# Layer 1 of a CIN tower: the 16 leftover product rows as one stacked, rounded matmul

**Trace summary.** One profiled execution on the slowest core, in us unless ns is written; L12 is line 12 of the kernel. 1 busy time (PEld: TensorE's weight loads), 2 busy tenths in 40 slices (PEclk: granted clock), 3 DMA queues, 4 the chain that ended last, 5 costly groups with the idle time before them and its releaser, 6 DMA issues.

```text
span 983.2 us, 18069 instructions
## 1 busy us (share of the span) xinstructions
PE 914.3 (93%) x3596; PEld 663.1 (67%) x3596; DVE 761.8 (77%) x2350; ACT 637.4 (65%) x2188; POOL 756.9 (77%) x421
## 2 busy tenths in 40 slices
PE   0059999999999999999999999999999999999998
PEld 0027777777777777777677777777777767777763
DVE  3026988988888888888878888888988788888880
ACT  2006767676777767677677767677777767676761
POOL 6777877677788888988988888988876767677760
PEclk9999999999999999999999999999999999999998
DMA  5032111111111111212211111222111111111000
GB/s 173 12 96 55 40 42 45 52 51 51 53 45 41 42 41 46 54 53 53 53 50 40 40 42 43 53 53 53 51 51 37 39 34 42 51 51 51 1 1 0
DMA packets 34293, 46.20 MB, mean 47 GB/s; under 512 B 11329, under 2 KB 14145, under 8 KB 34146
## 3 DMA queue, kind: packets, MB, share of 16 engines
q1 hardware_dynamic: 30178, 43.89, 16.1%
q0 software_dynamic: 4096, 2.11, 1.4%
HBM read 6.10 MB, written 0.00 MB: 6 GB/s over the span
## 4 chain that ended last, share of the span: by engine, by line
PE 85%; DVE 6%; issue 3%; POOL 3%; SPq 1%; DMA 1%; DVEq 0%; ACT 0%; POOLq 0%
PE bank L644 22%; PE bank L646 22%; PE bank L645 22%; PE acc L631 14%; POOL rows L294 3%; DVE acc_v L525 3%; PE bank L622 2%; DVE z L488 1%; SPq L272 1%; PE bank L701 1%; PE bank L696 1%; DMA rolled<-x_rep 0%; PE acc L670 0%; PE bank L691 0%; DVE sum_v L241 0%
## 5 line engine op out<-in xcount | busy, mean ns | idle before, releaser
L322 POOL TENSOR_TENSOR acc_p<-acc_p,terms 128x1024 f32<-128x1024 f32 x223 | 550.4, 2468 | 154.2 <-ACT terms L436 151.2
L525 DVE SCALAR_TENSOR_TENSOR acc_v<-bank,scale,acc_v 128x128 f32<-128x128 f32 x1984 | 534.7, 340 | 134.0 <-PE bank L646 133.6
L436 ACT ACTIVATE terms<-bank,scale 128x128 f32<-128x128 f32 x1792 | 486.6, 382 | 204.5 <-PE bank L646 204.5
L644 PE MATMUL bank<-w_hi,cur_hi 128*128 128x512 f32 x1024 | 471.6, 461 | 2.9 <-DVE acc_v L525 2.8
L646 PE MATMUL bank<-w_hi,cur_lo 128*128 128x512 f32 x1024 | 406.8, 397 | 0.0
L645 PE MATMUL bank<-w_lo,cur_hi 128*128 128x512 f32 x1024 | 405.8, 396 | 0.0
L644 PEld LDWEIGHTS bank<-w_hi,cur_hi 128*128 128x128 f32 x1024 | 193.7, 189 | 86.4 <-DVE acc_v L525 38.7
L645 PEld LDWEIGHTS bank<-w_lo,cur_hi 128*128 128x128 f32 x1024 | 194.4, 190 | 76.1 <-issue 37.3
L646 PEld LDWEIGHTS bank<-w_hi,cur_lo 128*128 128x128 f32 x1024 | 193.7, 189 | 46.5
L631 PE MATMUL acc<-z,w 128*128 128x512 f32 x320 | 172.3, 621 | 16.1 <-DVE z L488 11.5
L488 DVE TENSOR_TENSOR z<-rolled,x_rep 128x512 f32<-128x512 f32 x160 | 138.4, 865 | 45.2 <-DMA rolled<-x_rep 43.2
(11 more groups left out here) (42 smaller groups left out, 185.6 us busy)
## 6 DMA issues: line engine op xcount, KB each, us to landing
rolled<-x_rep SPq DMA_DIRECT2D x512, 64.0 KB, 2.0
rolled<-x_rep SPq DMA_DIRECT2D x32, 192.0 KB, 2.5
w<-in_w SPq DMA_DIRECT2D x1, 2048.0 KB, 10.0
rows<-in_tbl,ids_sb POOLq DMA_INDIRECT x64, 2.5
w_top_sb<-in_w_top SPq DMA_DIRECT2D x2, 512.0 KB, 8.1
next_rows<-in_tbl,next_ids POOLq DMA_INDIRECT x64, 2.5
w<-in_w_forth SPq DMA_DIRECT2D x1, 320.0 KB, 3.2
w_back<-in_w_back SPq DMA_DIRECT2D x1, 320.0 KB, 3.5
```

The lines of the kernel that those rows point to most:

```text
L322: nc.gpsimd.tensor_tensor(acc4_p[:, par], acc4_p[:, par], terms[:, place], ALU.add).then_inc(s_added_p, 1)
L436: last = nc.scalar.activation(dest[:, c, hh], bank[:, N2 * hh:N2 * (hh + 1)], ACT.Copy, scale=scale[:, par, h, d:d + 1])
L525: nc.vector.scalar_tensor_tensor(out=total, in0=src, scalar=x_h, in1=total, op0=ALU.mult, op1=ALU.add).then_inc(s_added_v, 1)
L644: nc.tensor.matmul(bank[:], hi, w2_hi[:, g], start=True, stop=False)
```

**Timings so far.**

- time, median of 3 runs: 983.12 us (982.19 to 985.49)
- profiled execution: 985.05 us, span 983.2 us
- granted TensorE clock, mean: 0.993
- PE busy: 914.3 us (93%)
- PEld busy: 663.1 us (67%)
- DVE busy: 761.8 us (77%)
- ACT busy: 637.4 us (65%)
- POOL busy: 756.9 us (77%)
- chain that ended last: PE 85%, DVE 6%, issue 3%, POOL 3%
- L631 PE, fp32 K-tiles of layer 1, two passes each: x320, 172.3 us
- L488 DVE, products of layer 1: x160, 138.4 us

**Task.**

```python
# e: [512 batch, 32 fields, 32 dims], gathered from 32 tables
# filter_0: [1, 32*32, 128], filter_1: [1, 32*128, 128]
def _cin_forward(inputs, filters):
    x0 = inputs
    prev = inputs
    outs = []
    for W in filters:
        z = jnp.einsum('bhd,bmd->bhmd', x0, prev)
        b, h, m, d = z.shape
        z = z.reshape(b, h * m, d)
        cur = jnp.einsum('bpd,pn->bnd', z, W[0])
        cur = jax.nn.relu(cur)
        prev = cur
        outs.append(cur)
    result = jnp.concatenate(outs, axis=1)
    return jnp.sum(result, axis=-1)
# then: concat with dense_ctx [512, 16], two dense layers with bias and relu
# (272 -> 512 -> 256), and y = h @ W_top3
```

**Modification.** The leftover rows become K-tile 0 and come first. The rotation by 16 is brought to 96 partitions, so that the same products stand three times. `w_few` holds, on its three groups of 32 rows, the rounded weights, the same again, and the weights' rest; `few` holds the rounded products, the products' rest, and the rounded products. One rounded matmul over 96 rows then gives hi x w_hi + lo x w_hi + hi x w_lo. ScalarE makes the rounded copy (step 15), VectorE subtracts it for the rest (step 16), and the matmul stands at step 18, ahead of the first full K-tile; before, the first K-tile stood at step 16. The four full K-tiles stay fp32. `w_few` is made once at the start.

```diff
 PER_STEP = HG * ED
 UNITS = G * PER_STEP
 J = 5
+FEW = 3 * F
 EARLY = 26
 GATHER_TILES = 8
 K1T = 3
...
 X_T = 8
 X_REP = 9
 PRODUCT = [14, 16, 18, 20, 22]
-LAYER1 = [16, 18, 20, 22, 24]
+FEW_HI = 15
+FEW_LO = 16
+LAYER1 = [18, 18, 20, 22, 24]
 CUR1_HI = 27
 CUR1_LO = 28
 SUM1 = 30
...
         x_rep = sb("x_rep", [P, COLS])
         rolled = sb("rolled", [P, J, COLS])
         z1 = sb("z1", [P, J, COLS])
+        few = sb("few", [FEW, COLS], F32R)
+        w_few = sb("w_few", [FEW, N1], F32R)
         cur1_hi = sb("cur1_hi", [P, 2, COLS], F32R)
         cur1_lo = sb("cur1_lo", [P, 2, COLS], F32R)
         sum1 = sb("sum1", [P, BLOCKS, COLS])
...
             def shift(tile):
 
                 sp.wait_ge(s_x_rep, tile + 1)
-                for j in range(J - 1):
+                if due(tile):
+                    sp.wait_ge(s_z1, J * (tile - 1) + 1)
+                sp.dma_start(rolled[0:FEW, 0], x_rep[F // 2:F // 2 + FEW]).then_inc(
+                    s_rolled[0], 16)
+                for j in range(1, J):
                     if due(tile):
                         sp.wait_ge(s_z1, J * (tile - 1) + j + 1)
                     for q in range(Q):
-                        k = Q * j + q
+                        k = Q * (j - 1) + q
                         sp.dma_start(rolled[F * q:F * (q + 1), j], x_rep[k:k + F]).then_inc(
                             s_rolled[j], 16)
-
-                if due(tile):
-                    sp.wait_ge(s_z1, J * tile)
-                sp.dma_start(rolled[0:3 * F, J - 1], x_rep[F // 2:F // 2 + 3 * F]).then_inc(
-                    s_rolled[J - 1], 16)
 
             shift(0)
             with sp.Fori(1, NT) as tile:
...
             for g in range(0, G, 2):
                 nc.scalar.activation(w2_hi[:, g:g + 2], w2[:, g:g + 2], ACT.Copy).then_inc(
                     s_w2_hi, 1)
+            act.wait_ge(s_w1, 1)
+            nc.scalar.activation(w_few[:], w1[0:FEW, 0], ACT.Copy).then_inc(s_w_few_hi, 1)
 
             def stage(tile, pair, p):
 
...
                     act.wait_ge(s_z1, J * tile)
                 nc.scalar.activation(x_rep[:], bank_of(par, X_T, "x_t")[:],
                                      ACT.Copy).then_inc(s_x_rep, 1)
+
+            def few_hi(tile):
+
+                act.wait_ge(s_z1, J * tile + 1)
+                if due(tile):
+                    act.wait_ge(s_l1, J * (tile - 1) + 1)
+                nc.scalar.activation(few[:], z1[0:FEW, 0], ACT.Copy).then_inc(s_few_hi, 1)
 
             def relu_hi(tile, par):
                 act.wait_ge(s_l1, J * (tile + 1))
...
                             copy_scale(tile, its_pair, par)
                         for tile, _, par in layer1_work(pair, p, s, X_REP):
                             copy_x(tile, par)
+                        for tile, _, _ in layer1_work(pair, p, s, FEW_HI):
+                            few_hi(tile)
                         for tile, _, par in layer1_work(pair, p, s, CUR1_HI):
                             relu_hi(tile, par)
                         if live(2 * pair + p) and s % WAYS == 1:
...
         def _(dve):
             for total in (sum1, sum2_v, sum2_p):
                 nc.vector.memset(total[:], 0.0).then_inc(s_zeroed, 1)
-            nc.vector.memset(rolled[3 * F:, J - 1], 0.0).then_inc(s_zeroed, 1)
             dve.wait_ge(s_w1_in, 32)
             nc.vector.tensor_tensor(w1[:], w1[:], w1_back[:], ALU.add).then_inc(s_w1, 1)
             for n, g in enumerate(range(0, G, 2)):
...
                 nc.vector.tensor_tensor(w2_lo[:, g:g + 2], w2[:, g:g + 2],
                                         w2_hi[:, g:g + 2].bitcast(F32), ALU.subtract).then_inc(
                                             s_w2_lo, 1)
-            dve.wait_ge(s_zeroed, 4)
+            dve.wait_ge(s_w_few_hi, 1)
+            nc.vector.tensor_tensor(w_few[2 * F:FEW], w1[2 * F:FEW, 0],
+                                    w_few[2 * F:FEW].bitcast(F32), ALU.subtract).then_inc(
+                                        s_w_few, 1)
+            dve.wait_ge(s_zeroed, 3)
 
             def product1(tile, j):
-                dve.wait_ge(s_rolled[j], 16 * (Q if j < J - 1 else 1) * (tile + 1))
+                dve.wait_ge(s_rolled[j], 16 * (Q if j else 1) * (tile + 1))
 
                 if due(tile):
-                    dve.wait_ge(s_l1, J * (tile - 1) + j + 1)
-                nc.vector.tensor_tensor(z1[:, j], rolled[:, j], x_rep[:], ALU.mult).then_inc(
-                    s_z1, 1)
+                    if j:
+                        dve.wait_ge(s_l1, J * (tile - 1) + j + 1)
+                    else:
+                        dve.wait_ge(s_few_hi, tile)
+                rows = slice(0, P if j else FEW)
+                nc.vector.tensor_tensor(z1[rows, j], rolled[rows, j], x_rep[rows],
+                                        ALU.mult).then_inc(s_z1, 1)
+
+            def few_lo(tile):
+
+                dve.wait_ge(s_few_hi, tile + 1)
+                part = few[F:2 * F]
+                nc.vector.tensor_tensor(part, z1[F:2 * F, 0], part.bitcast(F32),
+                                        ALU.subtract).then_inc(s_few, 1)
 
             def relu_lo(tile, par):
 
...
                         for j in range(J):
                             for u, _, _ in layer1_work(pair, p, s, PRODUCT[j]):
                                 product1(u, j)
+                        for u, _, _ in layer1_work(pair, p, s, FEW_LO):
+                            few_lo(u)
                         for u, _, par in layer1_work(pair, p, s, CUR1_LO):
                             relu_lo(u, par)
                         for u, its_pair, _ in layer1_work(pair, p, s, SUM1):
...
         @block.tensor
         def _(pe):
             pe.wait_ge(s_ident, 16)
-            pe.wait_ge(s_w1, 1)
+            pe.wait_ge(s_w_few, 1)
             pe.wait_ge(s_w2_lo, G // 2)
 
             def bank_free(tile, p, s, use):
...
 
             def layer1(tile, j):
 
+                if j == 0:
+                    pe.wait_ge(s_few, tile + 1)
+                    if due(tile):
+                        pe.wait_ge(s_sum1, tile)
+                    nc.tensor.matmul(acc1[:], w_few[:], few[:], start=True, stop=False).then_inc(
+                        s_l1, 1)
+                    return
                 pe.wait_ge(s_z1, J * tile + j + 1)
-                if j == 0 and due(tile):
-                    pe.wait_ge(s_sum1, tile)
-                nc.tensor.matmul(acc1[:], w1[:, j], z1[:, j], start=j == 0,
+                nc.tensor.matmul(acc1[:], w1[:, j], z1[:, j], start=False,
                                  stop=j == J - 1).then_inc(s_l1, 1)
 
             def mix(tile, par, s):
...
     for p in range(P):
         q, i = divmod(p, F)
         for j in range(J):
-            k = Q * j + q if j < J - 1 else F // 2
-            if j == J - 1 and p >= F // 2:
+            k = Q * (j - 1) + q if j else F // 2
+            if j == 0 and (q == 3 or i >= F // 2):
                 continue
             m = (i + k) % F
             forth[p, j] = i * F + m
```

More of the change, by code:

```diff
@@ L174, in tower @@
         s_w1 = sem("s_w1")
+        s_w_few_hi = sem("s_w_few_hi")
+        s_w_few = sem("s_w_few")
         s_zeroed = sem("s_zeroed")
@@ L183, in tower @@
         s_z1 = sem("s_z1")
+        s_few_hi = sem("s_few_hi")
+        s_few = sem("s_few")
         s_l1 = sem("s_l1")
```

**Outcome.** The kernel now needs 10.9% more time.

The changed kernel takes 1092.81 us (median; 1088.83 to 1093.87), against 982.68 us for the kernel before in the same comparison: ratio 1.109, 95% interval 1.105 to 1.113. That is 110 us slower, where 13 us were forecast. The profiled execution of the changed kernel has a span of 1090.6 us.

What follows compares the result with a forecast made beforehand. TensorE was taken to bound the steady state; per tile -0.85 + 0.23 + 1.05, about +0.45 us, times 30 gives +13 us, so 996 us, range 983 to 1004.

Steps and rivals of the forecast that it cites:

- What bounds the kernel: In the steady state TensorE never rests: busy 27.00 of 27.00 us at full granted clock, VectorE 22.77, ScalarE 19.25.
- The fp32 K-tile replaced by one rounded matmul, -0.62 us a tile: On TensorE, a K-tile of about 0.85 us gives way to a 0.23 us matmul: -18.6 us in all by itself.
- The place: VectorE has next to no gap at the subtraction; TensorE waits 0.9 to 1.1 us at step 18's stacked matmul.
- The size of the subtraction, 0.68 us: VectorE's added subtraction of 512 columns was taken to resemble the cur_lo row, 0.68 us.
- The first two tiles: The first two of 32 tiles run before the steady state and should change little; no size given.

**Why the prediction was wrong.**

The forecast was 996 us, 13 above the kernel before, and the changed kernel took 1092.8. The main cause: VectorE's new subtraction, which forms the rest of the 16 leftover rows, reads both its inputs from SBUF, and in the steady state it stood still until GpSimd's running sum had ended, so that it took about 2.7 us in place of the forecast's 0.68. TensorE waited 2.4 to 2.96 us for it in each of 30 tiles, and after each of these waits ran for some microseconds at half clock. The shares, in the steady part (first to last scaling of a tile's first bank, 31 tiles' length), which went from 855.1 to 972.3 us:

| what | how it is seen | us |
|---|---|---|
| fp32 K-tile replaced by the rounded matmul, ScalarE's copy added | with the subtraction left out the part takes 832.9 | -22.2 |
| wait for the subtraction | with TensorE's wait filled by ten matmuls, 917.4 (TensorE's 30 waits in the changed kernel's trace add up to 82) | +84.5 |
| half clock after the wait | the rest, to 972.3 | +54.9 |
| start and end, outside the steady part | the two traces | -9.8 |

- **What bounds the kernel**: the forecast said TensorE, which never rests in the steady state. Nearly right before the change: TensorE was busy for 278.25 of 280 us, but in five tiles it waited 0.87 to 0.89 us for a product that GpSimd's sum had held to 2.6 us. After the change VectorE makes TensorE rest once in each tile.
- **The fp32 K-tile replaced by one rounded matmul, -0.62 us a tile**: right. With the subtraction left out the kernel took 954.1 us against 984.5 for the kernel before, and the steady part shrank by 0.7 us a tile, a little more than forecast.
- **The place**: right. It was foreseen that VectorE has no slack where the subtraction stands, that TensorE would arrive there about 0.85 us earlier and wait at the stacked matmul. With the subtraction at 0.68 us (one input moved to PSUM) TensorE's wait was 0.92 us, within the 0.9 to 1.1 that was forecast.
- **The size of the subtraction, 0.68 us: the step that failed.** It was taken from the subtraction for cur_lo, which has the same length but reads one input from PSUM. In the kernel before, that one took 676 to 692 ns in all 32 tiles, though GpSimd ran a sum during part of 31 of them. The products, with two inputs in SBUF, ranged from 671 to 2779 ns there, and that spread was the warning. The subtraction took 2600 ns on average in the changed kernel. With one input moved to PSUM, at the same place and size, it took 684 ns and the kernel 1003.1 us. With the order of the subtraction and the product ahead of it swapped, the subtraction took 977 ns on average and the product 2.73 us. The swapped run and the kernel before also show that neither the 32 rows, nor the rounded output, nor writing over an input makes an instruction slow. No run takes GpSimd's sums away; that they are what holds VectorE rests on the ends: in every trace a held instruction of 512 columns ended 0.54 to 0.56 us after GpSimd's, and a held one of 256 columns 0.28 to 0.29 us after. The Trainium skill, page "SBUF — State Buffer", section "SBUF: two separate sides", states that VectorE, when both inputs are in SBUF, and GpSimd share a port pair that one of them holds for its whole instruction while the other is blocked. The traces agree: what VectorE still has to do after GpSimd's end goes with its own columns (0.55 us for 512, 0.28 for 256), as if it began only then, and not with the length of GpSimd's sum.
- **Why the product ahead of it seldom paid this before the change**: GpSimd runs two sums in a row at this point, in the changed kernel 0.08 to 0.7 us apart. The product (at 505.89 us in the changed kernel, 516.83 before) starts in the first, gets through at its end in 1.0 us, and the second sum begins. Whatever VectorE instruction with two SBUF inputs comes next meets the whole second sum. Before, the scalings of the PSUM banks followed, which read one input from PSUM and took 329 to 354 ns in all tiles. In five tiles the product itself began about 0.3 us after the start of a sum and took 2.6 us, and TensorE waited for it.
- **The clock, left out of the forecast**: the second missing term, 54.9 us. The granted clock fell from 1.00 to 0.93 in the steady stretch from 120 to 400 us. After a wait of 2.96 us it was 0.50, and the matmuls of 512 columns started 0.42 us apart in place of 0.23. With the wait filled by ten useless matmuls each tile, the mean clock was 0.998 and the kernel was 52 us faster. The Trainium skill, page "TensorE: Matmul & The Clock Gate", section "Wait — 56ns, not 53.3ns?", gives 426.7 ns from start to start for 512 columns at 1.2 GHz, and the trace agrees (0.426 on average over seven such matmuls in another tile); the 215.7 ns that it gives at 2.4 GHz is a little less than the 0.234 us measured here, which is what counts for this kernel.
- **The first two tiles: "should change little" was wrong, in the kernel's favour.** Before, the first K-tile of tile 1 stood ahead of tile 0's mixing in TensorE's queue and waited 4.62 us until 70.59. Moved two steps later, it lets the mixing of layer 2 begin at 63.75 in place of 71.65 us, and the steady part 6.9 us earlier. The end was 2.9 us shorter. Its cause was not tested, but the granted clock in the last 23 us was 0.85 before and 1.00 after, which would fit. Together this gave 9.8 us.
- **Had the subtraction taken 0.68 us**, the forecast of 996 us would have been near the 1003.1 us measured with one input in PSUM, but in part by chance: there the later products were held by GpSimd as well (mean 1248 ns for 752) and TensorE waited 10.5 us for them, while the gain at the start worked the other way.

**What to carry to other kernels.**

Price a VectorE instruction by a row with its inputs in the same memories (SBUF and SBUF, or PSUM and SBUF), not by one of equal length; and where GpSimd is busy, lay GpSimd's timeline beside VectorE's at the very place of the new instruction, since the hold appears inside the duration of VectorE's instruction and not as idle time. A minimum and a maximum that lie a factor of four apart for one form (671 and 2779 ns here) are the sign. The waits of 2.4 to 2.96 us on an otherwise busy TensorE were paid one and two thirds times here, 84.5 us as waits and 54.9 us at half clock; where such a wait can't be removed, filling it with work is worth trying.

**What the runs showed of the hardware.**

- A VectorE product or subtraction of 512 columns with both inputs in SBUF took 0.67 to 0.69 us alone. When it met a GpSimd sum it ended 0.54 to 0.56 us after that sum; begun shortly after a sum of 1024 columns (2.4 us) it took 2.3 to 2.7 us in the tiles shown. With one input in PSUM it took 0.68 us, whatever GpSimd did (676 to 692 ns for cur_lo before the change, 683 to 684 ns in the run with one input in PSUM).
- This does not depend on the operation: scalar_tensor_tensor with both inputs in SBUF was held too (256 columns, 0.41 us alone, up to 1.44 and 1.9 us in the run with one input in PSUM).
- The hold went both ways: before the change some products began within 0.07 us of a GpSimd sum and took 0.67 to 0.68 us, and it was the sum that took up to 3.0 us in place of 2.4.
- TensorE's granted clock did not fall after waits of 0.72, 0.92 and 1.49 us, and fell to half after each of the 30 waits of 2.4 to 2.96 us, and after each of the 29 waits of 2.25 to 2.27 us with the order of subtraction and product swapped. No run had waits between 1.55 and 2.25 us in the steady part.
- Ten useless matmuls in each of 31 tiles made the kernel 52 us faster.
